# Causal triangle added in PSUM, weight codes in 2-byte words, feed-forward tiles loaded ahead

### What does this kernel compute?

```python
xn = layernorm(x)                                  # x: (8, 2048, 1024)
# attention, 16 heads of 64
q, k, v = split(xn @ w_in + b_in)
scores = q k^T / 8 + slope[h] * (kpos - qpos),  -inf where kpos > qpos
attn = softmax(scores) v @ w_out + b_out
# feed-forward, inner 4096, activations quantized to 8 bits, weights to -1, 0, 1
act_quant(x): scale = 127 / max|x| per row;  round(x * scale) / scale
weight_quant(w): scale = 1 / mean|w|;  clip(round(w * scale), -1, 1) / scale
bitlinear(x, w) = act_quant(x) @ weight_quant(w)^T
gate = silu(bitlinear(xn, w_gate));  up = bitlinear(xn, w_up)
y = x + attn + bitlinear(gate * up, w_down)
```

### What does the change do?

The diagonal of the scores is no longer multiplied after the exponential by VectorE. TensorE adds a constant tile (0 or -30000) to the scores in PSUM, as a product of an identity with that tile, ahead of the exponential. The weight codes are made from every fourth row of a group of 512 rows, transposed in words of 2 bytes into a tile of 4 chunks and stored once for the 4; they are loaded in runs of 256 bytes, and the matmuls read them at a stride of 2 bytes instead of 4. The activations are no longer permuted ahead of their transposes (one instruction where there were two). The tiles of the down product get four more buffers, and from tile 6 on are loaded three ahead.

```diff
         eb[:, c] = (SLOPES[h] * (kl - delta - GWH[h] / 2)).astype(np.float32)
-    m01 = (np.arange(128)[:, None] <= np.arange(128)[None, :]).astype(BFNP)
-    return eb, m01, np.eye(128).astype(BFNP)
+    tri = np.where(np.arange(128)[:, None] <= np.arange(128)[None, :], 0.0, -30000.0).astype(BFNP)
+    return eb, tri, np.eye(128).astype(BFNP)
+def n2T_at(s):
+    return s % 2 if s < 6 else (s - 4) % 6
...
-        self.s_mg = d("s_mg", [INNER, D // 4], I32).ap()
-        self.s_mu = d("s_mu", [INNER, D // 4], I32).ap()
-        self.s_md = d("s_md", [INNER, D // 4], I32).ap()
+        self.s_mg = d("s_mg", [INNER // 4, D * 2], BF16).ap()
+        self.s_mu = d("s_mu", [INNER // 4, D * 2], BF16).ap()
+        self.s_md = d("s_md", [INNER // 4, D * 2], BF16).ap()
         self.s_n2 = d("s_n2", [L, INNER // 2], I32).ap()
-        eb_np, m01_np, id_np = make_consts()
+        eb_np, tri_np, id_np = make_consts()
         self.c_eb = nc.inline_tensor(eb_np, name="c_eb")
-        self.c_m01 = nc.inline_tensor(m01_np, name="c_m01")
+        self.c_tri = nc.inline_tensor(tri_np, name="c_tri")
         self.c_id = nc.inline_tensor(id_np, name="c_id")
...
-        self.wsrc = [self.w_gate.rearrange("(t p) f -> t p f", p=128),
-                     self.w_up.rearrange("(t p) f -> t p f", p=128),
-                     self.w_down.rearrange("(t p) (s f) -> s t p f", p=128, s=4)]
+        self.wsrc = [self.w_gate.rearrange("(t p m) f -> t m p f", p=128, m=4),
+                     self.w_up.rearrange("(t p m) f -> t m p f", p=128, m=4),
+                     self.w_down.rearrange("(t p m) (s f) -> s t m p f", p=128, m=4, s=4)]
         self.wdst = [w.rearrange("(t p) f -> t p f", p=128) for w in (self.s_mg, self.s_mu, self.s_md)]
...
         self.wqb = [f(WB + 2048 * i, 1024) for i in range(NB)]
-        self.wqm = [b(WS + 512 * i, 512) for i in range(4)]
-        self.junk = b(WS + 2048, 1024)
-        self.cq = b(WS + 3072, 512)
+        self.wqm = [b(WS + 2048 * i, 2048) for i in range(2)]
+        self.cq = b(WS + 4096, 512)
+        self.bv_row = b(WS, 1024, 1)
...
         self.xn = [f(OU + 2048 * i, 1024) for i in range(2)]
-        self.ident = b(PB, 128)
         self.nq = b(PB + 128, 1024)
...
         self.nT = [b(WK + 1024 * i, 1024) for i in range(4)]
-        self.n2T = [b(OU + 4096 * i, 4096) for i in range(2)]
+        self.n2T = [b(OU + 4096 * i, 4096) for i in range(2)] + [b(X + 4096 * i, 4096) for i in range(4)]
         self.acc = [f(WB + 2048 * i, 1024) for i in range(2)]
...
                 e.dma_start(out=self.xr[par], in_=xv[s]).then_inc(self.d["d_res%d" % par], 16)
+                if s == 5:
+                    for ahead in (6, 7, 8):
+                        self.sp_n2T(e, ahead)
+                elif s > 5 and s + 3 < NT:
+                    self.sp_n2T(e, s + 3)
...
             _, w, c = CHUNKS[n]
-            src = self.wsrc[w][c] if w < 2 else self.wsrc[w][c // 8, c % 8]
+            src = self.wsrc[w][c // 4, c % 4] if w < 2 else self.wsrc[w][c // 8, c % 8 // 4, c % 4]
             e.dma_start(out=self.wqb[n % NB], in_=src).then_inc(self.d["d_w%d" % (n % NB)], 16)
...
-        for done in range(self.stored, upto):
-            w, c = divmod(done, 32)
-            e.wait_ge(self.dve["dve_code"], done + 1)
-            e.dma_start(out=self.wdst[w][c],
-                        in_=self.wqm[done % 4].bitcast(I32)).then_inc(self.d["d_code%d" % (done % 4)], 16)
-        self.stored = max(self.stored, upto)
+        for g in range(self.stored // 4, upto // 4):
+            w, c = divmod(g, 8)
+            e.wait_ge(self.dve["dve_code"], 4 * g + 4)
+            e.dma_start(out=self.wdst[w][c], in_=self.wqm[g % 2]).then_inc(self.d["d_code%d" % (g % 2)], 16)
+        self.stored = max(self.stored, upto // 4 * 4)
...
         self.sp_codes(e, n)
-        for i in range(4):
-            e.wait_ge(self.d["d_code%d" % i], 4 * n)
+        for i in range(2):
+            e.wait_ge(self.d["d_code%d" % i], 2 * n)
+    def sp_n2T(self, e, s):
+        at = n2T_at(s)
+        e.wait_ge(self.d["d_n2s0"], 16 * (s + 1))
+        e.wait_ge(self.d["d_n2s1"], 16 * (s + 1))
+        if 2 <= s < 6:
+            e.wait_ge(self.pe["pe_down"], 2 * (s - 1))
+        elif 6 <= s < 10:
+            e.wait_ge(self.pe["pe_gate"], 8 * NT)
+        elif s >= 10:
+            e.wait_ge(self.pe["pe_down"], 2 * (s - 5))
+        n2v = self.s_n2.rearrange("(t b i) (w q k) -> t q i w b k", b=4, i=32, q=4, k=32)
+        for q in range(4):
+            e.dma_start(out=self.n2T[at].bitcast(I32)[32 * q:32 * q + 32, :].rearrange("i (w b k) -> i w b k", b=4, k=32),
+                        in_=n2v[s, q]).then_inc(self.d["d_n2T%d" % at], 16)
...
-        e.dma_start(out=codes.bitcast(I32)[32 * q:32 * q + 32, :].rearrange("i (c g k) -> i c g k", c=2, k=32),
-                    in_=stored.rearrange("(g i) (c q k) -> q i c g k", i=32, q=4, k=32)[q]).then_inc(self.d[sem], 16)
+        e.dma_start(out=codes[32 * q:32 * q + 32, :].rearrange("i (c g r) -> i c g r", c=4, r=128),
+                    in_=stored.rearrange("(g i) (c q r) -> q i c g r", i=32, q=4, r=128)[q]).then_inc(self.d[sem], 16)
...
-        mg = self.mg.bitcast(F8).rearrange("p (c t o) -> p c o t", c=2, o=4)
-        mu = self.mu.bitcast(F8).rearrange("p (c t o) -> p c o t", c=2, o=4)
-        md = self.md.bitcast(F8).rearrange("p (c t o) -> p c o t", c=8, o=4)
-        nT = [tile.rearrange("p (c h t l) -> p c h l t", c=2, h=2, l=2) for tile in self.nT]
-        n2T = [tile.rearrange("p (c h t l) -> p c h l t", c=8, h=2, l=2) for tile in self.n2T]
+        mg = self.mg.bitcast(F8).rearrange("p (c t o) -> p c o t", c=4, o=2)
+        mu = self.mu.bitcast(F8).rearrange("p (c t o) -> p c o t", c=4, o=2)
+        md = self.md.bitcast(F8).rearrange("p (c t o) -> p c o t", c=16, o=2)
+        nT = [tile.rearrange("p (c t o) -> p c o t", c=4, o=2) for tile in self.nT]
+        n2T = [tile.rearrange("p (c t o) -> p c o t", c=16, o=2) for tile in self.n2T]
         for t in range(NT + LAG):
...
                         for c in range(ND):
-                            ins = e.matmul(self.P[g % 6][:], nT[t % 4][:, c // 4, c % 4 // 2, c % 2],
-                                           codes[:, c // 4, c % 4, 512 * oc:512 * oc + 512],
+                            ins = e.matmul(self.P[g % 6][:], nT[t % 4][:, c // 2, c % 2],
+                                           codes[:, c // 2, c % 2, 512 * oc:512 * oc + 512],
                                            start=(c == 0), stop=(c == ND - 1))
...
                     e.wait_ge(self.dve["dve_wsv"], 3)
-                e.wait_ge(self.d["d_n2T%d" % (s % 2)], 64 * (s // 2 + 1))
+                e.wait_ge(self.d["d_n2T%d" % n2T_at(s)], 64 * sum(n2T_at(i) == n2T_at(s) for i in range(s + 1)))
                 for half in range(2):
...
                     for c in range(NO):
-                        ins = e.matmul(self.P[6 + half][:], n2T[s % 2][:, c // 4, c % 4 // 2, c % 2],
-                                       md[:, c // 4, c % 4, 512 * half:512 * half + 512],
+                        ins = e.matmul(self.P[6 + half][:], n2T[n2T_at(s)][:, c // 2, c % 2],
+                                       md[:, c // 2, c % 2, 512 * half:512 * half + 512],
                                        start=(c == 0), stop=(c == NO - 1))
...
         a, z = st["wlo"], st["whi"]
-        e.matmul(self.P[at["bank"]][0:128, 0:z - a],
+        ins = e.matmul(self.P[at["bank"]][0:128, 0:z - a],
                  self.k_fm[hp % 2][64 * loc:64 * loc + 64, 128 * ki:128 * ki + 128],
                  self.q_fm[hp % 2][64 * loc:64 * loc + 64, a:z],
-                 start=True, stop=True, tile_position=(64 * loc, 0)).then_inc(self.pe["pe_score"], 1)
+                 start=True, stop=True, tile_position=(64 * loc, 0))
+        if st["mask"] is not None:
+            m = st["mask"] - a
+            ins = e.matmul(self.P[at["bank"]][0:128, m:m + 128], self.ident, self.tri, start=False, stop=True,
+                           skip_group_check=True)
+        ins.then_inc(self.pe["pe_score"], 1)
...
         e.wait_ge(self.act["act_exp"], at["exp"])
-        if at["mask"]:
-            e.wait_ge(self.dve["dve_mask"], at["mask"])
         if st["first"] and self.evac_of_bank[key]:
...
             e.wait_ge(self.act["act_abs"], 32 * w + r)
-        e.activation(out=self.junk, in_=self.wqb[n % NB], func=AF.Abs,
+        e.activation(out=self.wqb[n % NB], in_=self.wqb[n % NB], func=AF.Abs,
                      accum_out=self.accs[:, r:r + 1]).then_inc(self.act["act_abs"], 1)
...
                     e.wait_ge(self.dve["dve_nb"], t)
-                for h in range(2):
-                    own.inc(e.tensor_scalar(out=self.nq.rearrange("t (c h p l) -> t h c p l", c=2, h=2, l=2)[:, h],
-                                            in0=self.xt[t % 4].rearrange("t (c p h l) -> t h c p l", c=2, h=2, l=2)[:, h],
```

(65 more changed lines are left out.)

### What did one profiled run look like?

One profiled execution on the slowest core, in us unless ns is written; L12 is line 12 of the kernel. 1 busy time (PEld: TensorE's weight loads), 2 busy tenths in 40 slices (PEclk: granted clock), 3 DMA queues, 4 the chain that ended last, 5 costly groups with the idle time before them and its releaser, 6 DMA issues.

```text
span 1380.4 us, 19536 instructions; the slowest of 8 cores (1361.2 to 1380.4 us)
## 1 busy us (share of the span) xinstructions
PE 1210.6 (88%) x5265; PEld 485.4 (35%) x5304; DVE 793.8 (58%) x1423; ACT 529.6 (38%) x957; POOL 120.5 (9%) x171
## 2 busy tenths in 40 slices
PE   2879787777878887799999999999998999999996
PEld 1333232222322222233444344444443444344342
DVE  6884443675676888321266588888874534511121
ACT  3665798658676666611455211122110011000000
POOL 3211010121111011000000000000000000000000
PEclk9999898989988987799999999999999999999998
DMA  9467895867786678979666437476449134487783
GB/s 184 118 171 159 214 231 148 230 174 200 222 210 216 187 198 187 137 158 207 250 190 188 141 119 174 133 178 120 133 96 196 45 91 107 107 183 170 168 196 77
DMA packets 349001, 228.22 MB, mean 165 GB/s; under 512 B 290144, under 2 KB 304864, under 8 KB 348896
## 3 DMA queue, kind: packets, MB, share of 16 engines
q1 hardware_dynamic: 315696, 176.35, 52.1%
q0 software_dynamic: 30896, 42.23, 13.7%
q10 hardware_dynamic: 2304, 8.39, 1.8%
HBM read 184.72 MB, written 50.46 MB: 170 GB/s over the span
## 4 chain that ended last, share of the span: by engine, by line
PE 62%; DVE 13%; DMA 9%; issue 8%; ACT 5%; SPq 2%; DVEq 1%; POOL 0%; ACTq 0%; POOLq 0%
PE pb L605 30%; PE pb L623 15%; PE pb L681 5%; DMA ar<-s_rec 4%; PE pb L584 4%; ACT ar L805 3%; PE pb L713 3%; PE pb L697 3%; DMA s_rec<-ar 2%; DVE ar L1030 2%; DVE ar L1032 1%; DMA ar<-s_n 1%; PE pb L552 1%; SPq L483 1%; DVE ar L912 1%
## 5 line engine op out<-in xcount | busy, mean ns | idle before, releaser
L605 PE MATMUL pb<-ar 128*128 128x512 fp8e4 x2048 | 462.9, 387 | 0.9 <-DVE ar L876 0.9
L805 ACT ACTIVATE ar<-pb,ar 128x512 bf16<-128x512 f32 (+3 forms) x522 | 264.5, 606 | 128.7 <-PE pb L697 127.9
L605 PEld LDWEIGHTS pb<-ar 128*128 128x128 bf16 x2048 | 196.4, 96 | 265.9 <-issue 1.6
L623 PE MATMUL pb<-ar 128*128 128x512 fp8e4 x1024 | 233.5, 388 | 12.5 <-DMA ar<-s_n 9.6
L780 ACT ACTIVATE ar<-pb,ar 128x512 f32<-128x512 f32 x128 | 88.0, 688 | 377.4 <-PE pb L605 375.5
L681 PE MATMUL pb<-ar 128*128 128x512 bf16 x487 | 140.0, 415 | 45.0 <-DVE ar L1057 20.1
L954 DVE SCALAR_TENSOR_TENSOR ar<-pb,ar 128x512 f32<-128x512 f32 x128 | 94.2, 741 | 129.9 <-PE pb L605 129.2
L713 PE MATMUL pb<-ar 128*65 128x512 bf16 (+3 forms) x502 | 145.1, 374 | 26.0 <-DVE ar L1048 19.1
L623 PEld LDWEIGHTS pb<-ar 128*128 128x128 bf16 x1024 | 98.3, 96 | 147.2 <-issue 17.8
L697 PE MATMUL pb<-ar 64*128 64x512 bf16 (+3 forms) x502 | 118.4, 371 | 21.4 <-ACT ar L805 16.7
L792 ACT ACTIVATE ar<-ar 128x1024 bf16<-128x1024 f32 x96 | 103.2, 1075 | 1.9 <-DMA ar<-w_down 1.9
(11 more groups left out here) (85 smaller groups left out, 765.8 us busy)
## 6 DMA issues: line engine op xcount, KB each, us to landing
ar<-w_gate SPq DMA_DIRECT2D x64, 512.0 KB, 5.4
ar<-w_up SPq DMA_DIRECT2D x64, 512.0 KB, 5.2
ar<-w_down SPq DMA_DIRECT2D x64, 512.0 KB, 5.9
ar<-x SPq DMA_DIRECT2D x32, 512.0 KB, 5.1
s_n<-ar POOLq DMA_DIRECT2D x32, 512.0 KB, 6.0
ar<-s_n SPq DMA_DIRECT2D x64, 256.0 KB, 7.5
ar<-s_rec POOLq DMA_DIRECT2D x32, 256.0 KB, 6.9
s_acc<-ar ACTq DMA_DIRECT2D x16, 512.0 KB, 7.6
```

Source lines behind the costliest of these rows:

```text
L605: ins = e.matmul(self.P[g % 6][:], nT[t % 4][:, c // 4, c % 4 // 2, c % 2], codes[:, c // 4, c % 4, 512 * oc:512 * oc + 512], start=(c == ...
L623: ins = e.matmul(self.P[6 + half][:], n2T[s % 2][:, c // 4, c % 4 // 2, c % 2], md[:, c // 4, c % 4, 512 * half:512 * half + 512], start=( ...
L805: ins = e.activation(out=self.p_sb[loc][at["ring"]][:, q0 - 512 * j:q1 - 512 * j], in_=self.P[at["bank"]][0:128, q0 - st["wlo"]:q1 - st["w ...
```

### How long did it take before?

| what | value |
|---|---|
| median of 3 runs | 1378.48 us (1378.34 to 1379.33) |
| the profiled execution's own time | 1381.99 us |
| its span on the slowest core | 1380.4 us |
| spans of the 8 cores | 1361.2 to 1380.4 us |
| PE (TensorE matmul) busy | 1210.6 us, 88% |
| DVE (VectorE) busy | 793.8 us, 58% |
| ACT (ScalarE) busy | 529.6 us, 38% |
| chain that ended last | PE 62%, DVE 13%, DMA 9%, issue 8%, ACT 5% |
| DMA packets | 349001, of which under 512 B 290144 |

### What was expected?

In attention it saw no engine full, with TensorE in fixed order stopping for a late VectorE. From 1378 us it took 10 for the triangle, 7 for feed-forward waits and 3 for the first stage: 1358 us, range 1328 to 1390 us.

### Faster or slower?

Slower: a run takes 1.9% more time than it did.

| | before | after |
|---|---|---|
| median | 1378.9 us (1378.34 to 1384.19, 4 runs) | 1406.18 us (1401.29 to 1410.2, 4 runs) |
| ratio | | 1.0188, 95% interval 1.0141 to 1.0234 |
| the profiled execution's own time | 1381.99 us | 1403.18 us |
| span of the slowest core | 1380.4 us | 1401.6 us |
| DMA packets | 349001 | 289476 |

The account below looks back on a forecast made before the run.

Parts of the forecast that it names:

- The prediction's own way to the other side: Attention: all 42 us fall on TensorE, transposes keep evictions late, only 19.1 us return: 1391 us; chance of slower 0.21.
- at worst that doubles 42.7 us: VectorE's transposes of the weight codes: twice the elements at most double their 42.7 us of busy time.
- TensorE's 54.5 us of waits: Attention, TensorE waiting for VectorE: 19.1 us for masks, 20.1 us for query evictions, 15.3 us for key evictions.
- It gives TensorE back 40 us of those 54.5 us: Attention: removing VectorE's masks and their wait for exponentials recovers 40 us of TensorE's mask and eviction waits.
- 42 us are added to TensorE, 30 of them show: Attention: 24 us for 256 added products, about 18 us for heads no longer side by side; 30 us show.
- net -10 us for the triangle: Attention: 40 us of TensorE waits recovered against 30 us of added work showing, net minus 10 us.
- The new stride leaves TensorE's pace alone: Feed-forward products: reading the codes at the new stride was expected not to change TensorE's pace.
- Earlier loads of the down product's tiles, minus 7 us: Feed-forward: 9.6 us of waits for s_n go with earlier loads and shorter store chains, minus 7 us.
- First stage minus 3 us: First stage: one VectorE instruction fewer per tile, minus 3 us.

### Why was the prediction wrong?

Predicted were 1358 us with a range up to 1390 us and a chance of 0.72 of a gain; measured were 1406 us, a loss of 1.9%. The prediction's own way to the other side, 1391 us, lay 1 us outside its range already.

**The main cause: the transposes of the weight codes, 445 ns each before, 1320 ns after, 96 times: 84 us more of VectorE.** With the 4-byte transposes put back alone, the changed kernel took 1365.9 us, 0.9919 of the kernel before instead of 1.0188, about 40 us less. 28 us of it appeared before the output projection and 21 us in the gate and up products (medians of the cores, so they do not add up to the slowest core's 40 us). With 2-byte words written to neighbouring places it took 1369.3 us, in a single execution, at 711 ns each: 266 ns of the 875 ns come from twice the words, 609 ns from the writing at every fourth place. The Trainium skill, Vector Engine (DVE) Microarchitecture Reference, section 5.2, says that a port keeps its full rate only for runs of at least two adjacent 4-byte words, and gives 2.50 to 2.51 ns per column for an output alone that steps 24 words at every element, against 1.05 ns where all ports read and write adjacent words. This case has 2-byte words at steps of 8 bytes, and the stepping added 1.19 ns per word (609 over 512): the trace agrees in kind, in another geometry and with a smaller cost. Its section 3.8 has the transpose at one element per cycle and lane; that 512 words took 711 ns at 2 bytes and 712 ns at 4 bytes agrees.

**The step that failed: "at worst that doubles 42.7 us", and no term for it in the sum.** The prediction looked at the number of words and not at the places they are written to, so the worst case was set too low: 126.7 us, not 85 us. And it left this cost out of the sum, though its own first paragraph had put TensorE's 54.5 us of waits down to a late VectorE. The balance of VectorE in attention was the thing to draw up: 47 us of masks out, 64 transposes at 875 ns, 56 us, in. VectorE was busy 288.9 us in this stretch before and 298.9 us after (medians over the cores, 130 us to the output projection), so it had no more room than before; only its waits for the exponentials had gone.

**"It gives TensorE back 40 us of those 54.5 us" of waits for masks and evictions: in the changed kernel it did not.** The 19.1 us for the masks went, but the waits for the evictions of queries and keys stayed, 35.4 us before and 39.6 us after, and those for the heads' outputs rose from 5.6 to 14.6 us, as VectorE's new load took the masks' room. All of TensorE's idle time from 130 us to the output projection fell by 17 us, from 92.8 to 75.4 us (medians over the cores); with the 4-byte transposes put back it was 58.3 us. This was the prediction's way to the other side (1391 us), with the right mechanism and too small a size.

**"42 us are added to TensorE, 30 of them show", net -10 us for the triangle: this term held.** TensorE's busy time in that stretch rose by 39.7 us, from 355.0 to 394.7 us. The two heads' scores had run side by side and now start 0.48 us apart on the diagonal, for which the Trainium skill has a rule as well, in TensorEngine Tiling (Array Packing), Key Properties: a change of the tiling mode drains TensorE. The trace is in keeping with it, as the weights of the constant's product load only at 447.59 us, 0.31 us after the scores' start; no run here shows the drain by itself. The product was not the cause of the loss. With the triangle put back on VectorE beside the long transposes the kernel took 1421.4 us, 15 us more; with it put back beside the 4-byte transposes, 1369.4 us against 1365.9 us, a difference that the runs do not resolve on the slowest core, 8 us on the mean core. The output projection began 14 us later in the first case and 17 us later in the second.

**A cost that the prediction did not have and that stays open: 13 us in attention.** With 4-byte transposes and the triangle on VectorE, both as before the change, the output projection began at 591.5 us instead of 578.4 us. What in the rest of the change does it (the order of the weights' rows, the stores of four chunks at once, the two buffers) was not tried. With it the start of the output projection adds up: 13 us for this, less 17 us for the triangle, plus 28 us for the transposes make the 24 us that were lost.

**"The new stride leaves TensorE's pace alone": wrong, in the kernel's favour.** The pace of the 512-column products went from 225 to 216 ns, for 3072 products 28 us. With the stride of 4 bytes put back beside the 4-byte transposes the kernel took 1386.8 us instead of 1365.9 us. The prediction had no row for this claim; it took the pace before as that of the engine, when the output projection of the same kernel ran bf16 products of 512 neighbouring columns at 217 ns. The Trainium skill, SBUF — State Buffer, Door 1: The DMA port swizzle, has a note on 16-byte lines by which a step costs nothing as long as two accesses fall into one line; at 4 bytes four do, and the measurement says that it is not free here. Of these 28 us the slow kernel saw little: the gate and up stretch shortened by 5.1 us only, as VectorE fell behind there with the long transposes; with the 4-byte transposes the stretch was 21 us shorter still.

**"Earlier loads of the down product's tiles, minus 7 us": the sign was wrong.** With the loads put back to one tile at a time the kernel took 1395.2 us instead of 1406.2 us, and the last stretch 188.4 us instead of 199.6 us. The prediction counted the wait to be removed, 9.6 us, and not the queue: 12 loads in short runs hold SyncE's queue for 29.7 us, and the residual needed next is issued behind them. VectorE's wait for the residual was 26.1 us before, 82.8 us after, and 26.0 us with the loads put back.

**"First stage minus 3 us"**: the first score product came 1.0 us earlier.

Last, the gains were there: with the transposes written in 4-byte words and all else of the change the kernel is 0.8% faster than before. That variant leaves the codes in other places than the products expect; a kernel that is right and keeps the gain was not built. In it VectorE waits 105.8 us for the projections and 57.5 us for the reciprocals' transfers, and TensorE still waits 23.4 us for the evictions of keys and queries.

### What carries over to other kernels?

Where a change trades one engine's work for another layout, price every instruction whose words, places or steps change, not only the one that goes: a finer interleave written by an engine can cost more than it saves elsewhere (609 ns more on each of 96 instructions here). A loader that runs ahead must be priced in its queue too: what is needed next may stand behind it. If a wait for a late engine is to be recovered, draw up that engine's own balance over the stage. And where several things change at once, put them back one at a time and also together: only the kernel with both put back showed that something else costs 13 us.

### What did the runs show of the hardware?

- VectorE's 32 x 32 transpose takes 711 ns for 512 words of 2 bytes per partition and 712 ns for 512 of 4 bytes, 445 ns for 256 of 4 bytes, and 1320 ns for 512 words of 2 bytes written 8 bytes apart.
- A 512-column fp8 product goes at 216 ns with the moving elements 2 bytes apart (48 in 10.53 us) and at 225 ns with 4 bytes (48 in 10.97 us), both at a granted clock of 1.00.
- Two 64-row products of 512 columns took 0.39 us together; with a product of all rows and 128 columns between them the second started 0.48 us after the first.
- A 256 KB load in runs of 128 bytes held SyncE's queue for about 2.5 us (12 in 29.7 us); with the loads one tile at a time it was 1.9 us (4 in 7.66 us).
